# A graph attention stage with its exponentials in PSUM, a query table in two parts, and the node update's transfers on SyncE

**Profiler page.** One profiled execution on the slowest core, in us unless ns is written; L12 is line 12 of the kernel. 1 busy time (PEld: TensorE's weight loads), 2 busy tenths in 40 slices (PEclk: granted clock), 3 DMA queues, 4 the chain that ended last, 5 costly groups with the idle time before them and its releaser, 6 DMA issues. The chain is left out here.

```text
span 4153.4 us, 78906 instructions
## 1 busy us (share of the span) xinstructions
PE 3629.9 (87%) x22092; PEld 3076.5 (74%) x22092; DVE 3069.4 (74%) x7437; ACT 1608.4 (39%) x3250; POOL 2723.3 (66%) x2597
## 2 busy tenths in 40 slices
PE   8669987777648998989988977999999999999977
PEld 7437864444336777777777766999999999999976
DVE  8886632222248888888888856999999999999953
ACT  0002346666513444444444432333333333333347
POOL 0777777777767787777777824666666666666620
PEclk7799999999979999999999987999999999999999
DMA  1119943333247777777777735888888888888868
GB/s 47 43 27 261 294 128 101 99 100 101 87 123 207 206 209 203 203 208 208 207 207 206 203 94 177 218 218 218 218 217 219 216 218 217 217 217 217 217 186 288
DMA packets 373073, 752.64 MB, mean 181 GB/s; under 512 B 107411, under 2 KB 167507, under 8 KB 372549
## 3 DMA queue, kind: packets, MB, share of 16 engines
q0 software_dynamic: 182784, 485.87, 45.2%
q1 hardware_dynamic: 173988, 241.25, 19.0%
q10 hardware_dynamic: 15904, 20.63, 1.4%
HBM read 535.84 MB, written 211.66 MB: 180 GB/s over the span
## 5 line engine op out<-in xcount | busy, mean ns | idle before, releaser
L1606 POOL DMA_INDIRECT ms_node<-s_tab,ms_lane_send x784 | 801.3, 1022 | 626.6 <-DVE ms_prods L1733 477.4
L632 POOL DMA_INDIRECT record<-w_record,w_spot x784 | 822.6, 1049 | 345.9 <-issue 236.0
L897 POOL DMA_INDIRECT at_rows<-kv_tab,at_record x784 | 867.8, 1107 | 268.9 <-issue 234.3
L1849 PEld LDWEIGHTS ms_ps_m<-ms_near_y,ms_prods 128*128 128x128 f32 x6272 | 795.9, 191 | 45.3
L1849 PE MATMUL ms_ps_m<-ms_near_y,ms_prods 128*128 128x96 f32 x6272 | 814.7, 273 | 0.0
L1765 ACT ACTIVATE ms_dot<-ms_node,ms_lane_y 128x128 f32<-128x128 f32 x784 | 313.5, 400 | 947.5 <-DVE ms_dot L1711 919.0
L1728 DVE TENSOR_TENSOR ms_prods<-ms_ps_w,ms_node 128x384 f32<-128x384 f32 x784 | 427.8, 546 | 0.0
L1180 PE MATMUL at_ps_b<-at_m,at_near 128*128 128x264 f32 x1568 | 404.9, 400 | 11.3 <-DVE at_m L989 9.8
L1171 PE MATMUL at_ps_q<-at_q_window,at_near_t 128*128 128x256 f32 x1568 | 384.2, 386 | 17.1 <-DVE at_rows L978 15.9
L1726 DVE TENSOR_TENSOR ms_prods<-ms_ps_w,ms_node 128x256 f32<-128x256 f32 x784 | 327.8, 418 | 69.8 <-PE ms_ps_m L1849 68.3
L1828 PE MATMUL ms_ps_w<-w_mlp_hi,ms_h_parts 128*128 128x512 f32 x784 | 344.7, 440 | 24.0 <-DMA ms_h_parts<-parts 23.7
(11 more groups left out here) (197 smaller groups left out, 7209.1 us busy)
## 6 DMA issues: line engine op xcount, KB each, us to landing
msg_sum<-ms_sums POOLq DMA_DIRECT2D x112, 512.0 KB, 6.5
ms_h_parts<-parts SPq DMA_DIRECT2D x196, 256.0 KB
msg_sum<-w_zeros SPq DMA_DIRECT2D x50, 512.0 KB
ou_tot<-msg_sum SPq DMA_DIRECT2D x50, 512.0 KB, 5.3
parts<-pj_hT_hi SPq DMA_DIRECT2D x98, 256.0 KB, 2.1
parts<-pj_hT_lo SPq DMA_DIRECT2D x98, 256.0 KB, 2.1
att_sum<-at_window_sums POOLq DMA_DIRECT2D x112, 132.0 KB
at_q_window<-q_tab SPq DMA_DIRECT2D x112, 128.0 KB, 3.8
```

The costliest lines, as they stand in the source:

```text
L632: pool.indirect_dma_start(dram["record"], bass.IndirectOffsetOnAxis(ap=w["spot"][:, t:t + 1], axis=0), w["record"][:, t, :], None).then_in ...
L897: pool.indirect_dma_start(rows[:, k % 3, u, :], None, dram["kv_tab"], bass.IndirectOffsetOnAxis(ap=record[:, k % 4, u, 1:2], axis=0)).then ...
L1606: pool.indirect_dma_start(node[:, n, :, :].rearrange("p m c -> p (m c)"), None, dram["s_tab"], bass.IndirectOffsetOnAxis(ap=lane_send[:, k ...
L1849: return pe.matmul(ps_m[b][:, bass.ds(offset + first, PAD + SPAN)], prods[:, k % 4, product, :], places, start=False, stop=(k % W == W - 1 ...
```

**Starting point.**

- time, median of 3 runs: 4152.64 us (4148.17 to 4161.65)
- profiled execution: 4155.03 us, span 4153.4 us
- TensorE matmul busy: 3629.9 us (87%)
- VectorE busy: 3069.4 us (74%)
- GpSimd busy: 2723.3 us (66%)
- ScalarE busy: 1608.4 us (39%)
- DMA: 752.64 MB, mean 181 GB/s

**Computes.**

```python
h = relu(layernorm(x))
K, V, Q = h @ Wk + bk, h @ Wv + bv, h @ Wq + bq          # 8 heads of 32
att = exp(sum_d(Q[src] * K[dst]) / sqrt(32))             # per edge and head
agg = segment_sum(att / segment_sum(att, src)[src] * V[dst], src)
out = relu(relu(relu(agg) @ Wa + ba) @ Wf + bf)
x = x + h + out                                          # then the second layer:
h = relu(layernorm(x)); s = h @ W_up                     # per irreps block
w = MLP(edge_attr_8)                                     # 8 -> 64 -> 64 -> 64 -> 512, silu
x = x + h + W_out(segment_sum(w * s[src] * edge_attr_4, dst)) / 10
```

**Change tried.** In the first stage the MLP's third result for the subtraction is written to PSUM instead of SBUF, and the queries are also stored rounded and as the remainder (`q_split`). In the attention stage there are four buffers of gathered rows instead of three; the one-hot places are computed on ScalarE instead of VectorE; queries are spread by two fp32r matmuls instead of one in float32; the exponentials are written to PSUM for VectorE and a second time to SBUF for TensorE. In the node update layer 2 multiplies in float32 without split operands, and its bias is added by a matmul with a row of ones. The last node tile, which is padding, is updated first; a tile starts two blocks sooner after its windows, its chain has one step less, and the order of the stages on each engine is another. SyncE issues the loads of sums and the stores of the table instead of ScalarE.

```diff
@@ build_project
+            def round_q(i, n):
+                dve.tensor_copy(q_hi[:, j, :], q_out[:, j, :]).then_inc(q_hi_ready, 1)
+            def split_q(i, n):
+                dve.tensor_tensor(q_lo[:, j, :], q_out[:, j, :], q_hi[:, j, :].bitcast(F32), ALU.subtract).then_inc(q_lo_ready, 1)
...
-                act.activation(h3[HID:P, g % 2, :], ps_third[g % 2][HID:P, :], ACT.Silu,
+                act.activation(ps_h3[g % 2][HID:P, :], ps_third[g % 2][HID:P, :], ACT.Silu,
...
@@ build_attention
-    done_at = [min(-(-((t + 1) * P + SLACK) // w["nodes_per_window"]), tiles // W) for t in range(node_tiles)]
+    order = [node_tiles - 1, *range(node_tiles - 1)]
+    done_at = [0] + [min(-(-((t + 1) * P + SLACK) // w["nodes_per_window"]), tiles // W) for t in range(node_tiles - 1)]
...
-        windows_done = min(2 * ((t + 1) * P + SLACK) / w["nodes_per_window"], blocks)
-        starts.append(max(math.ceil(windows_done) + 8, starts[-1] + 4 if starts else 0))
+        windows_done = min(2 * (t * P + SLACK) / w["nodes_per_window"], blocks)
+        starts.append(max(math.ceil(windows_done) + 6, starts[-1] + 4 if starts else 0))
...
-        rows = s.sb("rows", [P, 3, U, 2 * HD])
+        rows = s.sb("rows", [P, 4, U, 2 * HD])
...
+            def load_part(t):
+                after(sync, scattered[0], 16 * done_at[t])
+                after(sync, a_ready, t - 1)
+                sync.dma_start(part[:, t % 2, :], dram["att_sum_t"][0][order[t], :, :]).then_inc(part_in[t % 2], 16)
+            def store_s(t):
+                sync.wait_ge(s_ready, t + 1)
+                sync.dma_start(dram["s_tab_t"][order[t], :, :], s_out[:, :]).then_inc(out_s, 16)
...
-                timetable(blocks, [(0, on_block, load_records), (0, on_block, load_window), (2, {0: 0}, load_wf)])
+                timetable(steps + 4, [(0, on_block, load_records), (0, on_block, load_window), (2, {0: 0}, load_wf),
+                                      (4, on_tile, load_part), (12, on_tile, store_s)])
...
-                after(pool, msg_ready, k - 2)
+                after(pool, msg_ready, k - 3)
...
-                dve.tensor_scalar(place[:, 0:t], record[:, k % 4, 0:t, 0], w["src_base"][:, v:v + 1], None,
-                                  ALU.subtract).then_inc(place_ready, 1)
...
+            def find_place(k):
+                act.activation(place[:, k % 2, 0:t], record[:, k % 4, 0:t, 0], ACT.Identity,
+                               bias=minus_base[:, v:v + 1]).then_inc(place_ready, 1)
...
-                dve.tensor_tensor(r1T_lo[:, :, :], r1T[:, :, :], r1T_hi[:, :, :].bitcast(F32),
-                                  ALU.subtract).then_inc(lo_ready, 1)
...
-                dve.tensor_tensor(dense[:, :], ps_back, w["bf"][:, :], ALU.add).then_inc(dense_ready, 1)
-                dve.wait_ge(dense_ready, t + 1)
-                dve.scalar_tensor_tensor(out=w["xh"][:, t, :], in0=dense[:, :], scalar=0.0, in1=w["xh"][:, t, :],
+                dve.scalar_tensor_tensor(out=w["xh"][:, order[t], :], in0=ps_back, scalar=0.0, in1=w["xh"][:, order[t], :],
...
-                timetable(steps, [(3, on_block, score_edges), (4, on_tile, subtract_high), (6, on_tile, add_residual),
-                                  (0, on_block, find_near), (1, on_tile, normalise_sums), (7, on_tile, scales), (2, {0: 0}, split_wf),
-                                  (3, on_block, weigh_values)])
+                timetable(steps, [(6, on_tile, scales), (3, on_block, score_edges), (0, on_block, find_near),
+                                  (5, on_tile, add_residual), (1, on_tile, normalise_sums), (3, on_block, weigh_values)])
...
+                act.activation(ps_exp[k % 2][:, 0:t * H], score[:, k % 2, 0:t * H],
+                               ACT.Exp, scale=float(DK) ** -0.5).then_inc(exp_ready, 1)
                 after(act, summed, k - 1)
                 act.activation(m[:, k % 2, 0:t, HD:AW], score[:, k % 2, 0:t * H].rearrange("p (u h) -> p u h", h=H),
-                               ACT.Exp, scale=float(DK) ** -0.5).then_inc(exp_ready, 1)
+                               ACT.Exp, scale=float(DK) ** -0.5).then_inc(weight_ready, 1)
...
-                after(pe, prod_ready, k - 1)
+                after(pe, msg_ready, k - 1)
                 for u in range(size(k)):
-                    pe.matmul(ps_q[:, k % 2, u, :], near_t[:, k % 2, u * P:(u + 1) * P], q_window[:, v % 3, :],
-                              start=True, stop=True).then_inc(spread, 1)
+                    places = near_t[:, k % 2, u * P:(u + 1) * P]
+                    pe.matmul(ps_q[:, k % 2, u, :], places, q_window[:, v % 3, 0:HD].bitcast(F32R), start=True, stop=False)
+                    pe.matmul(ps_q[:, k % 2, u, :], places, q_window[:, v % 3, HD:2 * HD].bitcast(F32R),
+                              start=False, stop=True).then_inc(spread, 1)
...
+                pe.matmul(ps_back, ones[:, :], w["bf"][0:1, :], start=True, stop=False)
                 for c in range(4):
-                    pe.matmul(ps_back, r1T_hi[:, c, :], w["wf_hi"][:, c, :], start=(c == 0), stop=False)
-                    pe.matmul(ps_back, r1T_hi[:, c, :], w["wf_lo"][:, c, :], start=False, stop=False)
-                    last = pe.matmul(ps_back, r1T_lo[:, c, :], w["wf_hi"][:, c, :], start=False, stop=(c == 3))
+                    last = pe.matmul(ps_back, r1T[:, c, :], w["wf"][:, c, :], start=False, stop=(c == 3))
```

More of the change, by code:

```diff
@@ L325, in build_project @@
         q_out = s.sb("q_out", [P, 2, HD])
+        q_hi = s.sb("q_hi", [P, 2, HD], F32R)
+        q_lo = s.sb("q_lo", [P, 2, HD], F32R)
         kv_out = s.sb("kv_out", [P, 2, 2 * HD])
@@ L345, in build_project @@
         ps_third = ps_kv
+        ps_h3 = ps_r
         radial_in = [s.cleared_sem(f"radial_in{n}") for n in range(4)]
@@ L398, in store @@
                 sync.dma_start(dram["q_tab_t"][t, :, :], q_out[:, j, :]).then_inc(out_q[j], 16)
+                after(sync, q_lo_ready, t + 1)
+                sync.dma_start(dram["q_split_t"][t, :, 0:HD], q_hi[:, j, :].bitcast(F32)).then_inc(out_q[j], 16)
+                sync.dma_start(dram["q_split_t"][t, :, HD:2 * HD], q_lo[:, j, :].bitcast(F32)).then_inc(out_q[j], 16)
                 after(sync, kv_ready, t + 1)
@@ L418, in _ @@
             for j in range(2):
-                sync.wait_ge(out_q[j], 16 * tiles // 2)
+                sync.wait_ge(out_q[j], 48 * tiles // 2)
                 sync.wait_ge(out_kv[j], 16 * tiles // 2)
@@ L536, in add_bias @@
                 dve.wait_ge(multiplied, t + 1)
-                after(dve, out_q[j], 16 * (2 * i + n // 2))
+                after(dve, out_q[j], 48 * (2 * i + n // 2))
                 dve.tensor_tensor(q_out[:, j, :], ps_q[j][:, :], w["bqkv"][:, 0:HD], ALU.add).then_inc(q_ready, 1)
@@ L546, in add_residual @@
                 dve.tensor_tensor(w["xh"][:, t, :], x[:, n, :], h[:, j, :], ALU.add).then_inc(xh_ready, 1)
-            software_pipeline(dve, tiles, 4, [(1, scales), (3, add_residual), (4, subtract_high), (6, add_bias), (0, moments)])
+            software_pipeline(dve, tiles, 4, [(1, scales), (3, add_residual), (6, add_bias), (4, subtract_high), (6, round_q),
+                                              (0, moments), (6, split_q)])
             def split_h3(g):
                 dve.wait_ge(h3_ready, g + 1)
-                dve.tensor_tensor(parts[g % 4][HID:P, :], h3[HID:P, g % 2, :], parts[g % 4][HID:P, :].bitcast(F32),
+                dve.tensor_tensor(parts[g % 4][HID:P, :], ps_h3[g % 2][HID:P, :], parts[g % 4][HID:P, :].bitcast(F32),
                                   ALU.subtract).then_inc(parts_ready, 1)
@@ L741, in landed @@
     def landed(k):
-        return 16 * sum(size(b) for b in range(k % 3, k + 1, 3))
+        return 16 * sum(size(b) for b in range(k % 4, k + 1, 4))
     with ExitStack() as ctx:
@@ L758, in build_attention @@
         record = s.sb("record", [P, 4, U, 2], I32)
[L759 to L762, removed]
+        place = s.sb("place", [P, 2, U])
         with ExitStack() as shared:
@@ L776, in build_attention @@
         r1T = s.sb("r1T", [P, 4, P])
[L777 to L780, removed]
+        hT = s.sb("hT", [P, D])
+        ones = s.sb("ones", [1, P])
+        minus_base = s.sb("minus_base", [P, tiles // W])
         h = s.sb("h", [P, 4, MUL])
         s_out = s.sb("s_out", [P, D])
-        q_window = s.sb("q_window", [P, 3, HD])
+        q_window = s.sb("q_window", [P, 3, 2 * HD])
         near = s.sb("near", [P, 6, U, P])
-        near_t = s.sb("near_t", [P, 2, U * P])
+        near_t = s.sb("near_t", [P, 2, U * P], F32R)
         window_sums = s.sb("window_sums", [P, 2, AW])
@@ L792, in build_attention @@
         ps_q = s.ps("ps_q", [P, 2, U, HD])
+        ps_exp = [ps_q[:, b, 0, 0:U * H] for b in range(2)]
         ps_b = s.ps("ps_b", [P, U, D])
@@ L800, in build_attention @@
         out_s = s.sem("out_s")
-        wf_in = s.sem("wf_in")
```

(75 more changed lines are left out.)

58 lines of the change are left out of this document (26 added, 32 removed).

**Outcome.** Slower: a run takes 7.8% more time than it did.

The changed kernel takes 4483.0 us (median of 4 runs, 4469.44 to 4487.13) against 4156.37 us for the kernel before on the same chips: a ratio of 1.0782, 95% interval 1.0751 to 1.0813. (The kernel before took 4147.14 and 4145.91 us beside the two groups of runs further down, so differences between runs of different groups are good to some 10 us.) The profiled execution's span is 4479.3 us, 325.9 us more than before (4153.4 us).

A forecast was written before the change was run, and what follows sets the result against it. The prediction took GpSimd to bound the attention stage at about 10.75 us per window. From 4152 us it subtracted 35 us for the windows and 30 us for the tail, giving about 4088 us, range 4040 to 4130 us.

The forecast's parts named there:

- Its sum: Whole kernel: 4152 us less 35 us in the attention stage and 30 us in the tail, about 4088 us.
- the one sentence that names that queue: SyncE's queue: in-order waits for sums and stored rows hold back record loads, costing gathers 2 us or more per node tile.
- a floor of 10.75 us per window: Attention stage: GpSimd's gathers, their issue time and window sums take about 10.75 us per window, against 11.08 us before.
- The strongest way to the slow side: Attention stage: SyncE's waits delay record loads, gathers starve, kernel takes about 4190 us; chance of slower 0.07.
- The exponentials in PSUM change little by themselves: Attention stage: writing the exponentials to PSUM was said to change little by itself; no size was given.
- VectorE loses work and stays under the floor: Attention stage: VectorE loses one-hot places (24.5 us for one shape), bias addition (27.9 us) and a subtraction, staying under GpSimd's floor.
- the issue time: GpSimd's idle time before gathers with no wait shown, 185.2 us between 1300 and 2330 us, taken as the instruction's own cost.
- The extra projection work: First stage: the added projection work was said to hide behind the sorting scatter, so no time was counted for it.
- The tail: Node work after the last gathers, some 80 us for four tiles: one tile fewer and earlier starts gain 25 to 35 us.
- the 65 in the sum: Forecast gains: 35 us from gathers in the attention stage and 30 us from the tail.

**Why the prediction was wrong.**

Two steps of the prediction failed. Its sum has no term for moving the loads of the node update's sums to SyncE, which cost 265 to 340 us; the one sentence that names that queue has it delay something else, at 2 us per node tile. And it took the exponentials in PSUM to change little by themselves, without a reason, where they cost 73 to 148 us. (Below, a block is 4 or 3 edge tiles, and two blocks make one of the 112 windows; a block is "weighted" when VectorE has multiplied its values by the exponentials.)

**The main cause.** The kernel became 7.8% slower mainly because SyncE issues the load of a node tile's sums too late in its order. The load stands behind a load of edge records, which SyncE may issue only when the gather of the block at which the tile starts has landed. GpSimd may issue that gather only when the block four earlier has been weighted. But in VectorE's order the sums are wanted before the block two earlier is weighted. So once per node tile VectorE waits for a load that waits for a gather, and the gathers in turn wait for VectorE's late weighted values. Between 1400 and 2300 us of the changed kernel VectorE idled 128.6 us for the sums and GpSimd 122.7 us for weighted values, in 33 waits. With the load two steps sooner in SyncE's order, one number changed, the kernel took 4222.75 us instead of 4483.0; with ScalarE issuing again, 4218.44 us.

**The second cause.** The exponentials in PSUM lie in the bank of the spread queries, so TensorE's spread of the queries two blocks later must wait for the weighted values instead of the product of queries and keys. In TensorE's order the turn (transposition) of the next one-hot matrix stands behind the held spread, ScalarE copies that matrix before it makes the next exponentials, and the next weighted values need these. With the exponentials back in SBUF as well as ScalarE issuing, the kernel took 4070.82 us (both parts undone), 147.6 us less than with ScalarE issuing alone. The wait put alone into that kernel, with no exponential in PSUM, cost 142.9 us (4213.75 us); TensorE then idled 139.3 us between 1400 and 2200 us for weighted values, and ScalarE 242.1 us for the turned matrix, against 124.0 us without the wait.

**The two together.** They overlap. The late loads cost 264.6 us with the exponentials in PSUM and 339.5 us without; the exponentials cost 147.6 us with the loads in time, 72.7 us with them late, and 81 us alone in the kernel before. Together they are 412.2 us, and the rest of the change gains 76 us (4070.82 against 4147.14 us). How those 76 us divide among the parts of the rest (the fourth buffer of rows, the places on ScalarE, the bias in a matmul and others), no run separates.

Point by point:

- *GpSimd sets the pace of the attention stage, and with a fourth buffer of rows it keeps a floor of 10.75 us per window, 35 us in all.* This was so for the rest of the change: with both parts undone the stretch of the gathers was 1207.0 us against 1235.8 before, 28.8 us less, and a window took 1207.0 / 112 = 10.78 us. It failed for the change as made. GpSimd's rate is a limit only while the engines do not wait for each other in a circle; in the changed kernel GpSimd was busy for 216.50 of 400 us, and a window took 1606.6 / 112 = 14.3 us.
- *The strongest way to the slow side: SyncE's in-order waits for sums and stored rows hold back record loads, and gathers starve by 2 us or more per node tile, about 4190 us.* The queue was the right one; which transfer holds back which, and the price, were wrong. The sums held back no record load: SyncE waited 1.4 us for them in 900 us, and no wait for stored rows shows there. The record loads, which wait for gathers (741.7 us), held back the loads of sums, which cost 264.6 / 50 = 5.3 us per node tile, or 339.5 / 50 = 6.8. That a queue which waits for gathers nearly all the time would pass this on to whatever stands behind could be read from the two timetables in the diff and from the wait of each gather for weighted values; the step that was not taken is to follow one load from its issue to its user.
- *The exponentials in PSUM change little by themselves.* This looked at the operand and not at the wait, which the diff moves from the product to the weighted values in one line. It was 73 to 148 us.
- *VectorE loses work and stays under the floor.* It lost about 1 us per window (691.55 us busy of 800 at 11.03 us per window before, 9.5 us; 630.72 of 800 at 10.78 us with both parts undone, 8.5 us). In the changed kernel this did not matter: idle time took its place.
- *Issuing an indirect transfer takes GpSimd 1.40 us also in the first stage, where VectorE is nearly idle; the issue time is the instruction's own cost, and nothing is gained there.* The idle part, 0.30 us per scatter, did stay. The busy part did not: the record scatter took 969 ns instead of 1110 between 700 and 1100 us, when VectorE's only work there (97 us of the 400 before) had one operand in PSUM, and the first stage became 37.4 us shorter.
- *The extra projection work hides behind the sorting scatter.* It would have hidden behind the scatter of before, which ended at 1173 us. In the changed kernel the scatter ends at 1113 us, and the stage waits for the MLP, whose first subtraction comes at 585.0 us instead of 573.7 and whose last at 1137.4 instead of 1126.1. So some 11 us now show; that they are the extra projection work is likely, but no run leaves it out.
- *The tail gives 25 to 35 us.* From the last gather to the first gather of the message stage it was 6.3 us less in the changed kernel. The node work behind the last window sum did shrink, from 90.8 to 72.4 us, but that sum itself came 24.5 us after the last gather instead of 12.4. With both parts undone the gain was 17.7 us (85.5 against 103.2 us), about six tenths of the forecast.

Without its two faults the change would have been near the forecast (4070.82 against 4088 us), but partly by luck: the gathers and the tail gave 28.8 + 17.7 = 46.5 us of the 65 in the sum, and 38.9 us came from the first stage, for which the sum had nothing. What failed for the change as made is that no circle of waits was looked for.

**What to carry to other kernels.**

When a transfer moves to another queue, follow it from what stands ahead of it there to the engine that takes it: the wait of its neighbour becomes its own, and if that neighbour waits for the taker, the stage slows while every engine idles, as here, where one place in SyncE's order was worth 260 us. When a buffer is put into space that is shared with another, read the price from the wait that protects it, and from what stands behind that wait in the engine's order, not from the operand. A floor from one engine's busy time holds only as long as no circle of waits is longer.

**What the runs showed of the hardware.**

Where VectorE reads both operands from SBUF, GpSimd's indirect transfers beside it take longer. Two of the kernels, both with ScalarE issuing and with the spread waiting for the weighted values, differ only in where the exponentials lie and in the second exponential, and take nearly the same time (4218.44 and 4213.75 us): with the exponentials in PSUM the mean gather between 1400 and 2200 us was 982 ns, in SBUF 1081 ns. By their timelines between 1400 and 2000 us, gathers beside VectorE's product of values and exponentials took 1.23 us in the mean with the exponentials in SBUF and 0.96 us with them in PSUM; those beside neither this product nor the one-hot comparison took 0.98 us in both. In the kernel before, moving the exponentials alone took the mean gather from 1109 to 1000 ns.

In the first stage, where VectorE's subtraction had both operands in SBUF and now has one in PSUM, the mean record scatter went from 1110 to 969 ns. No run makes that edit alone, but the trace of the kernel before agrees: VectorE's last subtraction there starts at 1126.1 us, and every scatter begun after 1127 us took 0.96 or 0.97 us:

```profile
1126.13 0.69 DVE L552 TENSOR_TENSOR pj_hT_lo<-pj_x,pj_hT_lo 64x512 fp32r<-64x512 f32 x1 [2.14 <-ACT pj_x L605]
1126.41 1.25 POOL L632 DMA_INDIRECT record<-w_record,w_spot  x1 [0.31 <-issue]
1127.97 0.97 POOL L632 DMA_INDIRECT record<-w_record,w_spot  x1 [0.30 <-issue]
```

The means of the stretch, first the kernel before, then the kernel after, both between 700 and 1100 us:

```profile
L632 POOL DMA_INDIRECT record<-w_record,w_spot x283 | 314.3, 1110 | 86.3 <-issue 86.3
...
L552 DVE TENSOR_TENSOR pj_hT_hi<-pj_x,pj_hT_hi 64x512 fp32r<-64x512 f32 x71 | 48.9, 689 | 152.1 <-ACT pj_x L605 152.1
```

```profile
L649 POOL DMA_INDIRECT record<-w_record,w_spot x315 | 305.1, 969 | 96.0 <-issue 96.0
...
L569 DVE TENSOR_TENSOR pj_hT_hi<-pj_ps_r,pj_hT_hi 64x512 fp32r<-64x512 f32 x72 | 50.0, 694 | 152.8 <-ACT pj_ps_r L622 152.8
```

The subtraction itself took as long from PSUM (694 ns) as from SBUF (689 ns). The Trainium skill, on its page "SBUF — State Buffer", section "Who interferes with whom", says that a VectorE instruction with two SBUF inputs contends with a GpSimd instruction that reads SBUF, and that one with at most one SBUF input does not, outside the modes in which VectorE uses two ports. These traces agree, with 99 ns per gather (1081 against 982 ns) and 141 ns per scatter. That what GpSimd reads there is the transfer's row numbers, which lie in SBUF, is not shown.

The first stage gained less than the scatters did, 37.4 us where the last scatter came 60.0 us sooner (1112.49 against 1172.45 us): GpSimd idled for 34.88 us instead of 12.28 us before the first gather, since the stage now ends with the MLP, whose last subtraction starts at 1137.4 us.
